# Three attention stages of a fused audio tower rewritten as chained phase pipelines, with the last routing placed inside the rotary stage

## The diff under test

- `phased` is generalised to three or four phases. L2F gets four, L3A and L3F three. A stage in `CHAINED` hands its draining turns to the next stage, where they are interleaved with the first turns.
- PSUM is divided by phase, not by slot: two banks for the head, four for the middle, two for the tail; each phase is shared by even and odd groups. The turned probabilities pass through the tail's two banks in two halves.
- ScalarE applies the layer norm and makes both copies of the turned probabilities. In L2F it also copies the raw scores out of PSUM and computes the exponentials as 32 activations a group, each with its own row's maximum as bias, so that VectorE no longer subtracts it.
- The convolution becomes three accumulating matmuls with diagonal weights. The output biases are added on TensorE, the causal mask of L3A and L3F too.
- L3F gets its second norm factor from the first one's variance, holds the routing of L3M in its third phase, and has `WARM` matmuls (bf16, 128x512) before several steps.

```diff
-LINKS = {"L2A": 27, "L2F": 21, "L3A": 15, "L3F": 30}
+LINKS = {"L2A": 27}
 SCHEDULE = {
     "L2A": (19, "0101000010100100100011111010101011010111101011001100"),
-    "L2F": (14, "1010101100101010110101110010010101000101"),
-    "L3A": (7, "01000101010101001101011010110011001011"),
-    "L3F": (8, "011010101011010011011110110100011010010000"),
 }
 ATTN_STAGES = ("L0A", "L1A", "L2A", "L2F", "L3A", "L3F")
...
-FUSED = {"L0M": "L0A", "L1M": "L1A"}
+FUSED = {"L0M": "L0A", "L1M": "L1A", "L3M": "L3F"}
 PHASES = {
     "L0A": ((0, 10, 24, 35), "01121210101002010210111222210122102"),
     "L1A": ((0, 7, 17, 31), "0112200012221102220120211112222"),
+    "L2F": ((0, 6, 12, 17, 27), "233013233023101032333210110"),
+    "L3A": ((0, 6, 11, 21), "110221220212002102202"),
+    "L3F": ((0, 6, 13, 30), "012221221202221102120222012022"),
 }
+CHAINED = ("L2F", "L3A")
+WARM = {"L2F": {}, "L3A": {"front": 1, "weigh": 3, "out": 4}, "L3F": {"front": 1, "scores": 8, "weigh": 4, "proj": 3, "rows": 8, "logits": 5}}
...
     cuts, order = PHASES[stage]
-    def turn(x, groups_of):
-        steps = {p: body(t, par) for p, (t, par) in groups_of.items()}
-        at = list(cuts[0:3])
-        for mark in order:
-            p = int(mark)
-            if p in steps:
-                steps[p](at[p])
-            at[p] += 1
+    count = len(cuts) - 1
+    def turn(*running):
+        marks = []
+        for r, (cuts_, order_, steps) in enumerate(running):
+            at = list(cuts_)
+            for i, mark in enumerate(order_):
+                p = int(mark)
+                if p in steps:
+                    marks.append((i / len(order_), r, steps[p], at[p]))
+                at[p] += 1
+        for _, _, step, level in sorted(marks, key=lambda mark: mark[0:2]):
+            step(level)
     def static(x):
-        turn(x, {p: (x - p, (x - p) % 2) for p in range(3) if 0 <= x - p < g.groups})
-    static(0)
-    static(1)
-    with eng.Fori(1, g.groups // 2) as i:
+        return cuts, order, {p: body(x - p, (x - p) % 2) for p in range(count) if 0 <= x - p < g.groups}
+    draining = g.draining.pop(eng, [])
+    late = max(0, len(draining) - (count - 1))
+    for last in draining[:late]:
+        turn(last())
+    full = (count - 1 + 1) // 2
+    for x in range(2 * full):
+        turn(static(x), *(last() for last in draining[late + x:late + x + 1]))
+    with eng.Fori(full, g.groups // 2) as i:
         for c in range(2):
-            turn(i, {p: (i * 2 + (c - p), (c - p) % 2) for p in range(3)})
-    static(g.groups)
-    static(g.groups + 1)
+            turn((cuts, order, {p: body(i * 2 + (c - p), (c - p) % 2) for p in range(count)}))
+    rest = [lambda x=x: static(x) for x in range(g.groups, g.groups + count - 1)]
+    if stage in CHAINED:
+        g.draining[eng] = rest
+        return
+    for last in rest:
+        turn(last())
...
 PHASE_LINKS = {"L0A": (NORM_LINKS, 2 + RSQRT_LINKS - 1 + 1 + NORM_LINKS + 2, 3 + RSQRT_LINKS + 1 + NORM_LINKS + 3 + NORM_LINKS + ROUTE_LINKS),
-               "L1A": (2 + 2 * NORM_LINKS, 1, 2 + NORM_LINKS + ROUTE_LINKS)}
+               "L1A": (2 + 2 * NORM_LINKS, 1, 2 + NORM_LINKS + ROUTE_LINKS),
+               "L2F": (NORM_LINKS, 0, 4, 1), "L3A": (NORM_LINKS, 1, 1),
+               "L3F": (NORM_LINKS + RSQRT_LINKS + 3, 1, 2 + 4 + RSQRT_LINKS + ROUTE_LINKS)}
...
+def bias_pieces_dve(g, v, link, bias, at):
+    left, high, mid = g.left[:, :], g.bias_b[:, at:at + D], g.part_b[:, at:at + D]
+    pick = lambda i: g.c("ident")[:, i:i + 1]
+    link(v.tensor_copy(high, bias))
+    link(v.tensor_tensor(left, bias, high, ALU.subtract))
+    v.tensor_copy(mid, left)
+    link(v.tensor_scalar(high, high, pick(0), None, ALU.mult))
+    v.scalar_tensor_tensor(high, mid, pick(1), high, ALU.mult, ALU.add)
+    link(v.tensor_tensor(left, left, mid, ALU.subtract))
+    link(v.scalar_tensor_tensor(high, left, pick(2), high, ALU.mult, ALU.add))
+PIECE_LINKS = 5
...
+def front_late_dve(g, v, link, head, t, n, f):
+    v.wait_ge(g.slot_free, n + SLOTS - g.groups)
+    v.wait_ge(g.xn_ready, f - 1)
+    v.sem_inc(g.wait_carrier, 1)
+    norm_dve(g, v, link, head, [g.h[:, bass.ds(t * GT + i, 1), :] for i in range(GT)], 1e-5)
+    shift_dve(g, v, head, GT).then_inc(g.norm_ready, 1)
+def front_late_act(g, a, head, t, ready):
+    a.wait_ge(g.norm_ready, ready)
+    a.sem_inc(g.wait_carrier_act, 1)
+    normalise_act(g, a, head, [g.h[:, bass.ds(t * GT + i, 1), :] for i in range(GT)],
+                  [g.xn[head][:, i:i + 1, :] for i in range(GT)]).then_inc(g.xn_ready, 1)
+def turn_half_pe(g, pe, s, half):
+    for r in range(2):
+        for tile in range(GT):
+            c = (2 * half + r) * 512 + tile * P
+            ins = pe.transpose(g.ps[s][:, r, tile * P:(tile + 1) * P], g.pr[s][:, c:c + P], g.c("ident"))
+    ins.then_inc(g.probs_turned, 1)
+def turned_half_act(g, a, s, k, half):
+    a.wait_ge(g.probs_turned, (k - g.unturned) * 2 - 1 + half)
+    a.activation(g.pt[s][:, 1024 * half:1024 * half + 1024], g.psf[s][:, 0:1024], ACT.Copy)\
+        .then_inc(g.pt_ready_v if half else g.pt_ready_a, 1)
+def add_late_dve(g, v, s, t, k):
+    v.wait_ge(g.out_done, k)
+    h = g.h[:, bass.ds(t * GT, GT), :]
+    return v.tensor_tensor(h, g.ps[s][:, 1, :].rearrange("p (t d) -> p t d", d=D), h, ALU.add)
+def late_tail_pe(g, pe, s, k, level, free, warm, wo, bias=None):
+    if level == 0:
+        pe.wait_ge(*free)
+        pe.sem_inc(g.wait_carrier_pe, 1)
+        keep_warm_pe(g, pe, g.ps[s][:, 0, :], warm.get("turn", 0))
+        pe.wait_ge(g.probs_ready, (k - g.unturned) * 2 - 1)
+        turn_half_pe(g, pe, s, 0)
+    if level == 2:
+        pe.wait_ge(g.pt_ready_a, k)
+        pe.wait_ge(g.probs_ready, (k - g.unturned) * 2)
+        turn_half_pe(g, pe, s, 1)
+    if level == 4:
+        pe.wait_ge(g.v_ready, k)
+        pe.wait_ge(g.pt_ready_v, k)
+        pe.sem_inc(g.wait_carrier_pe, 1)
+        keep_warm_pe(g, pe, g.ps[s][:, 0, :], warm.get("weigh", 0))
+        weigh_values_pe(g, pe, s).then_inc(g.values_weighed, 1)
+    if level == 6:
+        pe.wait_ge(g.o_ready, k)
+        keep_warm_pe(g, pe, g.ps[s][:, 1, :], warm.get("out", 0))
+        turn_out_pe(g, pe, s, o_tile(g, s), 0).then_inc(g.o_turned, 1)
+    if level == 8:
+        keep_warm_pe(g, pe, g.ps[s][:, 1, :], warm.get("proj", 0))
+        pe.wait_ge(g.oT_ready, k)
+        if bias is None:
+            project_out_pe(g, pe, s, wo, 1).then_inc(g.out_done, 1)
+            return
+        pe.matmul(g.ps[s][:, 1, :], g.ones_b[0:3, :], bias.unsqueeze(1).to_broadcast([3, GT, D]), start=True, stop=False)
+        for i in range(GT):
+            cols = slice(i * P, (i + 1) * P)
+            ins = pe.matmul(g.ps[s][:, 1, cols], g.oT[s][:, cols], wo, start=False, stop=(i == GT - 1))
+        ins.then_inc(g.out_done, 1)
...
+def l2f_left(g):
+    return g.a[:, 32:48, :].rearrange("p t d -> p (t d)")
...
+    raw, taps = l2f_conv(g)
+    link(v.memset(raw, 0.0))
+    for k in (0, 2):
+        v.tensor_scalar(taps[k], g.c("ident"), w("conv")[:, k:k + 1], None, ALU.mult)
+    link(v.scalar_tensor_tensor(taps[1], g.c("ident"), w("conv")[:, 1:2], g.c("ident"), ALU.mult, ALU.add))
+    bias_pieces_dve(g, v, link, w("bo"), 0)
+    link.end()
...
 def l2f_pe(g, pe):
     w = lambda name: g.w("L2F", name)
...
+    raw, taps = l2f_conv(g)
+    warm = WARM["L2F"]
+    pe.wait_ge(g.fold_dve, FOLDS + L2F_FOLDS)
+    def group(t, par):
+        head, mid, tail = HEADF + par, MIDF + par, TAILF + par
         n, f, j, k = g.n0["L2F"] + t + 1, g.f0["L2F"] + t + 1, t + 1, g.k0["L2F"] + t + 1
+        def step(level):
+            if level == 2:
+                keep_warm_pe(g, pe, g.ps[head][:, 1, :], warm.get("front", 0))
+                front_pe(g, pe, head, f)
+            if level == 4:
+                keep_warm_pe(g, pe, g.ps[head][:, 1, :], warm.get("conv", 0))
+                pe.wait_ge(g.xT_ready, f)
+                for tap in range(3):
+                    ins = pe.matmul(g.ps[head][:, 1, :], taps[tap], raw[:, tap:tap + GTOK], start=(tap == 0), stop=(tap == 2))
+                ins.then_inc(g.f_conv_done, 1)
+            if level == 6:
+                pe.wait_ge(g.v_ready, k - 1)
+                pe.wait_ge(g.f_conv_ready, j)
+                project_qk_pe(g, pe, mid, w("qk")).then_inc(g.qk_done, 1)
+            if level == 8:
+                pe.wait_ge(g.q_ready, k)
+                keep_warm_pe(g, pe, g.ps[mid][:, 0, :], warm.get("scores", 0))
+                pe.wait_ge(g.k_ready, k - 2 * g.groups)
+                scores_pe(g, pe, mid).then_inc(g.scores_done, 1)
+            if level == 10:
+                pe.wait_ge(g.f_raw_ready, j)
+                keep_warm_pe(g, pe, g.ps[mid][:, 0, :], warm.get("values", 0))
+                values_pe(g, pe, mid, w("v"), g.xT[mid]).then_inc(g.v_done, 1)
+            if level >= 17:
+                late_tail_pe(g, pe, tail, k, level - 17, (g.slot_free, n - 1 + SLOTS), warm, w("wo"), g.bias_b[0:3, 0:D])
+        return step
```

(312 more changed lines are left out.)

428 lines of the change are left out of this document (111 added, 317 removed).

## The computation

```python
h = h + _L2_ffn_ref(_layernorm(h), ...)    # "L2F": convolution over tokens, attention that keeps 16 scores a row
h = h + _L3_attn_ref(_layernorm(h), ...)   # "L3A": local causal attention, LoRA weights, plus one global key
h = h + _L3_ffn_ref(_layernorm(h), ...)    # "L3F" and "L3M": rotary attention, then a mixture of experts

# L2F (names of the kernel): y = x + conv3(x) + b over the tokens; scores = q @ k.T * 128 ** -0.5;
#      scores under the 16th largest of a row are masked out; softmax, times v, times wo, plus bo
# L3A: softmax(causal(q @ k.T * 16 ** -0.5)) @ v + v of the first token; then w_out and b_out
def _L3_ffn_ref(x, ...):
    ...
    num_heads = 8
    h = x + mha_rope(rmsnorm(x, attn_norm_w), wq, wk, wv, wo, num_heads)
    out = h + moe_ffn(rmsnorm(h, ffn_norm_w), router_w, w1, w2)    # top 2 of 8 experts
    return out
```

## The kernel as it stood

| quantity | value |
|---|---|
| time, median of 3 | 5134.37 us (5129.8 to 5142.31) |
| profiled execution | 5139.24 us, span 5137.4 us, mean granted TensorE clock 0.842 |
| busy: PE, VectorE, ScalarE, GpSimd | 74%, 64%, 31%, 15% of the span |
| chain that ended last, by engine | PE 49%, DVE 27%, ACT 11%, issue 8% |

### Profiler output for the unedited kernel

The page is one execution under the profiler, slowest core; times in us unless marked ns, Lnnn a source line. Parts: engine busy times, 40 slices in busy tenths (PEclk is TensorE's granted clock), DMA queues, the critical chain, the costliest instruction groups (busy, mean ns, idle before and its releaser), DMA issues.

```text
span 5137.4 us, 97483 instructions
## 1 busy us (share of the span) xinstructions
PE 3822.0 (74%) x33801; PEld 2689.6 (52%) x33801; DVE 3287.1 (64%) x12785; ACT 1585.6 (31%) x2768; POOL 786.4 (15%) x815
## 2 busy tenths in 40 slices
PE   8999889998697999786777755444477766564696
PEld 3444466666574666573444433333355544444595
DVE  6777557666564777435666667888866677766312
ACT  0000155665453444353444321112122211111232
POOL 0000011112351222371000000000000000006553
PEclk9999889998897999897888876666688878885798
DMA  8010100000561110281000000000000000001466
GB/s 328 9 18 9 19 10 13 13 13 18 162 215 55 34 35 30 86 237 42 13 12 12 8 8 1 1 1 1 1 5 0 0 1 0 0 0 44 129 212 213
DMA packets 120824, 258.09 MB, mean 50 GB/s; under 512 B 21198, under 2 KB 64462, under 8 KB 118030
## 3 DMA queue, kind: packets, MB, share of 16 engines
q1 hardware_dynamic: 94862, 202.06, 13.0%
q0 software_dynamic: 25728, 53.53, 3.0%
HBM read 159.03 MB, written 96.47 MB: 50 GB/s over the span
## 4 chain that ended last, share of the span: by engine, by line
PE 49%; DVE 27%; ACT 11%; issue 8%; SPq 2%; DMA 1%; POOL 1%; DVEq 1%; ACTq 0%; POOLq 0%
PE bank L2342 11%; PE bank L1711 5%; PE bank L329 4%; DVE pt L1176 4%; PE bank L400 3%; PE bank L388 3%; DVE small L1171 3%; PE bank L1723 3%; PE bank L308 2%; PE bank L419 1%; PE bank L2138 1%; PE bank L408 1%; DVE stats L245 1%; PE bank L2133 1%; PE bank L1339 1%
## 5 line engine op out<-in xcount | busy, mean ns | idle before, releaser
L1621 POOL DMA_INDIRECT xs<-pr,where x192 | 187.0, 974 | 3547.5 <-DVE where L1926 3488.0
L2342 PE MATMUL bank<-w_big,pr 128*128 128x512 f32 x1260 | 553.6, 594 | 0.0
L1643 POOL DMA_INDIRECT ys<-qk,y_where x420 | 402.2, 958 | 323.1 <-DVE qk L2037 121.0
L1711 PE MATMUL bank<-xT,w_big 128*128 128x256 f32 x1400 | 357.8, 395 | 42.3 <-ACT xT L1794 22.8
L2342 PEld LDWEIGHTS bank<-w_big,pr 128*128 128x128 f32 x1260 | 235.5, 191 | 273.4 <-issue 273.4
L400 PEld LDWEIGHTS bank<-v,pt 128*64 128x64 f32 x5120 | 325.6, 152 | 71.1 <-issue 70.6
L400 PE MATMUL bank<-v,pt 128*64 128x34 f32 x5120 | 333.9, 237 | 36.9 <-issue 19.7
L1711 PEld LDWEIGHTS bank<-xT,w_big 128*128 128x128 f32 x1400 | 254.4, 194 | 94.1 <-ACT xT L1794 38.0
L329 PE MATMUL bank<-xT,w_attn 128*128 128x512 f32 x448 | 252.6, 713 | 53.5 <-DVE qk L1401 30.1
L1723 PE MATMUL bank<-w_big,pr 128*128 128x128 f32 x2240 | 284.3, 275 | 1.4 <-DVE pr L2023 1.4
L388 PE MATMUL bank<-const_sb,pr 128*128 128x128 f32 x1024 | 169.4, 331 | 147.4 <-DVE pr L1188 123.1
(11 more groups left out here) (373 smaller groups left out, 8008.4 us busy)
## 6 DMA issues: line engine op xcount, KB each, us to landing
w_big<-in_L3M SPq DMA_DIRECT2D x70, 512.0 KB
xs<-h SPq DMA_DIRECT2D x16, 2112.0 KB, 49.2
w_big<-in_L0M SPq DMA_DIRECT2D x70, 450.0 KB
qk<-xs SPq DMA_DIRECT2D x210, 132.0 KB
a<-ys SPq DMA_DIRECT2D x48, 512.0 KB, 4.1
w_big<-in_L1M SPq DMA_DIRECT2D x70, 321.0 KB
ys<-qk,y_where POOLq DMA_INDIRECT x420
...
```

Source lines behind the costliest of these rows:

```text
L1621: pool.indirect_dma_start(out=g.xs, out_offset=bass.IndirectOffsetOnAxis(ap=g.where[r][:, 2 * tile + k:2 * tile + k + 1], axis=0), in_=pay ...
L1643: pool.indirect_dma_start(out=g.ys, out_offset=bass.IndirectOffsetOnAxis(ap=g.y_where[c % RING][:, j:j + 1], axis=0), in_=tile_y(g, c)[:, ...
L1711: ins = pe.matmul(tile_up_ps(g, c, UP_AT[m.kind][chunk]), expert_w(g, m, c, "up")[:, chunk * P:(chunk + 1) * P], g.xT[c % 2][:, 0:SLOT], s ...
L2342: ins = pe.matmul(g.ps[s][:, 2 + half, :], g.pr[s][0:rows, k * P:(k + 1) * P], w[0:rows, k, half * 512:(half + 1) * 512], start=(k == 0), ...
```

## A guess before measuring

Waits along one group's chain leave the busiest engine idle under two slots, and phases on different groups can fill them. Savings of 181 us (L2F), 45 (L3A) and 171 (L3F with routing) sum to 397, so 4737 us, range 4650 to 4850.

## Timing with the edit

New time over old: 0.9217, so faster.

The changed kernel takes 4734.57 us (4731.17 to 4740.01, 4 runs) against 5138.24 us (5129.8 to 5142.31, 4 runs); the ratio is 0.9217, 95% interval 0.9201 to 0.9234. The saving is 404 us. The profiled execution has a span of 4729.2 us at a mean granted clock of 0.895.

A forecast was written before the change was run, and what follows sets the result against it.

The forecast's parts named there:

- Total: Whole kernel: 4737 us, 397 us saved over L2F, L3A and L3F with its routing; faster had chance 0.97.
- L2F, about 30.5 us a group because VectorE is left with 28: L2F: some 28 us of VectorE work remain, 30.5 a group with gaps; 488 us plus 45 for filling, 533, 181 less.
- L3A, TensorE bound at about 20 us: L3A: TensorE bounds it at about 20 us a group as VectorE falls to about 10; 325 us, 45 less.
- L3F, 31 us a group and 45 us to drain: L3F with routing: 31 us a group, 496, after L1A's 30, plus 45 to drain; 541 against 712, 171 less.
- The tail as the serial chain of L3F: L3F: a group's tail, turned probabilities to ranks, is one serial chain that may only start when the group before is placed.
- Warming matmuls as six us of TensorE work a group in L3F: L3F: TensorE is left with about 28 us a group, of which 29 warming matmuls are six.
- The way in which it could have come out slower: L2F, L3A, L3F: shared banks and in-order queues serialise the phases, 46, 25, 46 us a group, about 5210 us; slower 0.02.

## Afterwards

### Why the forecast time was right, and where its steps were not

The main cause of the measured 404 us: steps of several groups now stand between the dependent steps of one group in every in-order queue, so that waits of one group are filled with work of another. With only the order of levels inside a turn changed, and the same instructions, phases and banks, the kernel took 5969.92 us in place of 4734.57, slower than the kernel before. So the gain needs an order of this kind; only one other order was tried, and how much of the 404 us the order gives alone, no run measures.

By stage, 186 us came in L2F, where VectorE has 116 us less work and 70 us less idle time; 42 in L3A; and 174 in L3F with its routing, of which 103 hang on the routing's place inside the stage (with it taken out again the kernel took 4837.55 us). The work taken off VectorE is the second part. With 74 us of normalising and copies put back on it in L2F and L3A the kernel took 4828.12 us, 94 more, of which some 30 us are turns of L3A at a lower granted clock. Taking 94 us of such work off VectorE in the two-slot kernel gained 16 us (ratio 0.9965, 0.9952 to 0.9978), 37 us in L2F less a loss behind it. The parts do not add up, and no run gives each a share of its own; the exponentials on ScalarE and the convolution and biases on TensorE were not tested one by one.

Point by point:

- **Total.** 4737 us were forecast, 4734.57 measured, inside the range of 4650 to 4850. By stages: L2F 533 forecast, 528 measured; L3A 325 and 328; L3F with the routing 541 and 538. The saving by stage, forecast as 181, 45 and 171 us, came out as 186, 42 and 174. That the total agrees within 3 us is in part luck: steps inside the stages missed and cancelled, above all in L3F.
- **L2F, about 30.5 us a group because VectorE is left with 28.** A turn takes 29.8 us, and VectorE is busy for 92% of the time (274.65 us in 300), some 27 to 28 us a turn. This holds. But "VectorE sets the turn" is only half of it. Leaving 6.3 us of selection out shortened a turn by 2.3 us, and putting 2.3 us back lengthened it by 3.9, about 3 of them between turns of like clock. The stage sits where VectorE's work and the chain through TensorE and ScalarE are nearly equal; the kernel gains little more from a shorter selection alone. The saving splits into 116 us less VectorE work and 70 us less idle time. In the two-slot kernel, too, L2F followed VectorE's work one to one (37 us less for 37 us taken off). The order matters there as well: with the levels in line a turn took 51.3 us.
- **L3A, TensorE bound at about 20 us.** The size holds, 19.5 in the steady part and 20.6 on average. So does the reason, as long as the clock is full: with 2.3 us a group put back on VectorE, turns at the full clock took 20.0 us, 0.5 more. What the forecast left out is the clock. It rose from 0.82 to 0.98 of the full 2.4 GHz, in a stretch where TensorE's busy share rose from 73% to 87%. In the kernel with the work put back, seven turns took 24.1 us at 0.79, the same 280 matmuls being busy for 22.0 us in place of 17.4, and they make 29 of the 39 us by which the stage grew. In a kernel without the stage's eight warming matmuls a group (and with less selection in L2F) turns took 17.9 us at the full clock, 20.3 to 21.9 at 0.77 to 0.83, and 19.8 on average.
- **L3F, 31 us a group and 45 us to drain.** This step missed twice, in opposite directions. A turn takes 33.2 us, 16 of them 531; behind L3A's last add only 7 us more are left, since L3F's first groups run beside L3A's last. The forecast counted a drain that the chaining hides, and took too short a turn; that the two errors nearly cancel is luck. The turn was taken from L1A, where TensorE was busy for 94% of the time at a clock of 0.96. Here, between 3935 and 4300 us, turns at 0.89 to 0.95 took 31.8 to 32.8 us and three at 0.72 to 0.86 took 35.4 to 37.0.
- **The tail as the serial chain of L3F.** The forecast said that a group's tail may start only when the group before is placed, and took this for what limits the turn. With the routing out of the turn it still took 29.6 us (26 at a clock of 0.93, about 31 at 0.83). The middle phase holds one set of four banks from the projections to the subtraction of the maximum, and the next group's projections start 0.04 us after it in that kernel. Fusing the routing gains 103 us: with it taken out the kernel took 4837.55 us. From the last rotary product to the last routing step 150 us disappear (64.6 us for 214.2), and 54 are paid inside.
- **Warming matmuls as six us of TensorE work a group in L3F.** They were counted as a cost. Taken out, the kernel took 4760.85 us, 26 more, with the stage's granted clock at 0.75 in place of 0.90 and a turn of 34.5 us. Some 17 to 21 us of the 26 lie in the stage; the others appear ahead of it and stay unexplained. Of the clock, the Trainium skill ("TensorE: Matmul & The Clock Gate", section "Part 1: The HAM clock gate") says that it has two levels, 1.2 and 2.4 GHz, and that the chip picks one by how busy TensorE has been. In L3F the trace agrees in direction: TensorE was busy for 88% of an inner stretch at a mean clock of 0.90 with the warming matmuls, and for 79% at 0.75 without. In L3A the busy share does not tell the two apart, 242.8 and 241.4 us of 275 at 0.99 and 0.86, as the same matmuls take longer at the lower clock.
- **The way in which it could have come out slower.** The forecast named shared banks and in-order queues that serialise the phases, at 5210 us. The mechanism exists: with the levels in line it gave 5970 us. The order strings of the change avoid it. The same page of the Trainium skill ("TensorE: Matmul & The Clock Gate", section "Architectural detail: the array is 16× 32×32, not 1× 128×128") says that VectorE and ScalarE work strictly in order and that TensorE only pulls weight loads ahead. The traces agree: in the kernel with the levels in line VectorE stood from 3321.6 to 3339.7 us before a division, while the selection of another group, whose scores ScalarE had copied out by 3314.0, stood behind it in the queue.
